# Four-layer gated cross-attention network: passes over head groups joined, softmax sums of pairs, fp32 products of two key tiles in one block, GpSimd adding all heads in layer 2, and another maximum in layer 3

### Which function is being tuned?

```python
# heads x width: layer 0 16x16 (masked, causal), layer 1 8x32, layer 2 16x64, layer 3 16x16
x = x + tanh(g_xattn[l]) * xattn_l(layernorm(x), ctx)      # l = 0..3
x = x + tanh(g_ffn[l])   * ffn_l(layernorm(x))
# xattn of layers 0 to 2, per head
a = softmax(q @ k.T * scale (+ masks), axis=keys); o = a @ v
# xattn of layer 3: the softmax runs over the heads
attn = softmax(scores, axis=heads); o = einsum('bhqk,bhkd->bhqd', attn, v)
```

### What was edited?

- Joint passes: the loops over pairs of groups go; all steps are written out (`STEPS = groups * TB`), and keys and values of the next group are loaded in turn into two slots. Nothing is made ahead of the last step any more.
- Blocks: the fp32 products of two key tiles (values and, in layer 1, ones) stand together after every second key tile's third head. The slots for exponentials become 3, 5 and 4 in layers 0, 1 and 2, those for queries 3 in layer 2.
- Sums of pairs (layer 1): for key tiles 0 to 9 GpSimd adds the exponentials of two key tiles, and TensorE multiplies the sum with ones.
- Layer 2: GpSimd adds all four heads.
- Layer 3: where the halves lie apart, VectorE reduces each half from PSUM and then the two results; ScalarE's copy goes.

```diff
-    POOL_HEADS = 3
-    E_SLOTS = 3 if beside else 2
+    paired = own_sum and not beside
+    E_SLOTS = 5 if paired else 4 if beside else 3
+    SUM_PAIRS = (KT - 3) // 2 if paired else 0
+    SUM_LAG = 4
...
-    Q_SLOTS = 4
-    STEPS = 2 * TB
-    more = groups > 2
-    PIECES = {1: {2: 0}, 2: {2: 0, 3: 1}, 3: {1: 0, 2: 1, 3: 2}}[taken]
+    Q_SLOTS = 3 if wide else 4
+    STEPS = groups * TB
+    VALUES_AFTER = 2
...
-    TILES_A_TURN = HG + len({3, *PIECES})
+    TILES_A_TURN = HG + 2
     STORES = {16: HG, 32: 1, 64: 2}[dh]
-    ahead_of = range(1, STEPS + (1 if more else 0))
+    ahead_of = range(1, STEPS)
...
+        e_pair = sb("e_pair", [P, 2, HG, TW]) if paired else None
...
-        with nc.Fori(0, groups // 2) as i, phase(
-                nc, "kv1_in", "kv0_in", "q_in0", "q_in1", "q_in2", "q_in3", "m_out", "m_in", "smax_ready", "smax_done",
+        with phase(
...
-            def accumulate(eng, s, kt, heads_, mine):
+            def accumulate(pool, s, kt):
 
                 kw = key_rows(kt)
-                eng.wait_ge(exp_done, scores_before(s, kt, HG))
+                pool.wait_ge(exp_done, scores_before(s, kt, HG))
                 if kt == 1 and s:
-                    eng.wait_ge(sum_done, s)
+                    pool.wait_ge(sum_done, s)
                 if kt > 1:
-                    eng.wait_ge(mine, accumulated(s, kt - 1))
+                    pool.wait_ge(acc_pool, accumulated(s, kt - 1))
                 t = s * KT + kt
-                a = acc[0:kw, heads_, :]
-                first = e_st[0:kw, (t - 1) % E_SLOTS, heads_, :] if kt == 1 else a
-                eng.tensor_tensor(a, first, e_st[0:kw, t % E_SLOTS, heads_, :], ALU.add).then_inc(mine, 1)
+                a = acc[0:kw, :, :]
+                first = e_st[0:kw, (t - 1) % E_SLOTS, :, :] if kt == 1 else a
+                pool.tensor_tensor(a, first, e_st[0:kw, t % E_SLOTS, :, :], ALU.add).then_inc(acc_pool, 1)
 
             if beside:
                 @block.gpsimd
                 def _(pool):
                     for s in range(STEPS):
                         for kt in range(1, KT):
-                            accumulate(pool, s, kt, slice(0, POOL_HEADS), acc_pool)
+                            accumulate(pool, s, kt)
+
+            if paired:
+                @block.gpsimd
+                def _(pool):
+                    for s in range(STEPS):
+                        for m in range(SUM_PAIRS):
+                            n, t = s * SUM_PAIRS + m, s * KT + 2 * m
+                            pool.wait_ge(exp_done, scores_before(s, 2 * m + 1, HG))
+                            if n >= 2:
+                                pool.wait_ge(pair_summed, n - 1)
+                            pool.tensor_tensor(e_pair[:, n % 2, :, :], e_st[:, t % E_SLOTS, :, :],
+                                               e_st[:, (t + 1) % E_SLOTS, :, :], ALU.add).then_inc(pair_added, 1)
+
+            def pairs_added(t):
+
+                s, kt = divmod(t, KT)
+                return s * SUM_PAIRS + min(kt // 2 + 1, SUM_PAIRS)
...
-                    if s + 2 < STEPS + (2 if more else 0):
-                        if s >= 3:
-                            sp.wait_ge(st_ready, (s - 2) * KT * HG)
+                    if s + 2 < STEPS:
+                        if s + 2 >= Q_SLOTS:
+                            sp.wait_ge(st_ready, (s + 3 - Q_SLOTS) * KT * HG)
                         load_q(sp, s + 2, group(s + 2), q_in[(s + 2) % Q_SLOTS])
-                    if s == TB and more:
-
-                        sp.wait_ge(st_ready, TB * KT * HG)
-                        load_k(sp, 0, group(STEPS), kv0_in)
-                        sp.wait_ge(pv_done, TB * KT)
-                        load_v(sp, 0, group(STEPS), kv0_in)
+                    ahead = group(s) + 1
+                    if s and s % TB == 0 and ahead < groups:
+
+                        sp.wait_ge(st_ready, s * KT * HG)
+                        load_k(sp, ahead % 2, ahead, kv_in[ahead % 2])
+                        sp.wait_ge(pv_done, s * KT)
+                        load_v(sp, ahead % 2, ahead, kv_in[ahead % 2])
...
                     if n == pv_banks:
+                        if kt < 2 * SUM_PAIRS:
+                            return
                         for j in range(HG):
-                            last = pe.matmul(C.ps[32 * j:32 * j + 32, SUM, :], C.ones32[0:kw, :], e[:, j, :], **flags)
+                            last = pe.matmul(C.ps[32 * j:32 * j + 32, SUM, :], C.ones32[0:kw, :], e[:, j, :], start=False,
+                                             stop=kt == KT - 1)
                     elif wide:
                         for j in (2 * n, 2 * n + 1):
                             last = pe.matmul(C.ps[64 * (j % 2):64 * (j % 2) + 64, PV + n, :], v[:, j, :], e[:, j, :], **flags)
                     else:
                         for j in range(HG):
                             last = pe.matmul(C.ps[32 * j:32 * j + columns, PV, :], v[:, j, :], e[:, j, :], **flags)
-                    if n == taken - 1:
+                    if n == taken - 1 or kt < 2 * SUM_PAIRS:
                         last.then_inc(pv_done, 1)
 
+                def pair_sum(s, m):
+
+                    n = s * SUM_PAIRS + m
+                    pe.wait_ge(pair_added, n + 1)
+                    for j in range(HG):
+                        last = pe.matmul(C.ps[32 * j:32 * j + 32, SUM, :], C.ones32[:, :], e_pair[:, n % 2, j, :], start=m == 0,
+                                         stop=False)
+                    last.then_inc(pair_summed, 1)
+
                 def sum_up(s):
 
                     pe.wait_ge(acc_pool, accumulated(s, KT - 1))
-                    pe.wait_ge(acc_dve, accumulated(s, KT - 1))
...
-                            if j in PIECES and kt:
-                                values(s, kt - 1, PIECES[j])
-                            elif j in PIECES and s:
-                                values(s - 1, KT - 1, PIECES[j])
+                            if j == VALUES_AFTER and kt % 2 == 0:
+                                key_tiles = [(s, kt - 2), (s, kt - 1)] if kt else [(s - 1, KT - 1)] if s else []
+                                for at, tile_of_keys in key_tiles:
+                                    for n in range(taken):
+                                        values(at, tile_of_keys, n)
+                                if 0 <= kt - SUM_LAG < 2 * SUM_PAIRS:
+                                    pair_sum(s, (kt - SUM_LAG) // 2)
                             if j == 3 and s and kt == 1 and beside:
                                 sum_up(s - 1)
-                            if j in PIECES or j == 3:
+                            if j >= VALUES_AFTER:
...
                             act.wait_ge(pv_done, before + 1)
+                            if paired:
+                                act.wait_ge(pair_added, pairs_added(before))
                             if beside:
-                                n = accumulated(*divmod(before, KT))
-                                act.wait_ge(acc_pool, n)
-                                act.wait_ge(acc_dve, n)
+                                act.wait_ge(acc_pool, accumulated(*divmod(before, KT)))
...
-                        if n in ADD_AT:
-                            accumulate(dve, s, ADD_AT.index(n) + 1, slice(POOL_HEADS, HG), acc_dve)
...
-                if not together(1):
-                    copy_half(1)
...
-                    if u + 2 < UNITS and not together(u + 2):
-                        copy_half(u + 2)
...
-                    dve.wait_ge(copied, apart_before(u) + 1)
-                    dve.tensor_tensor(m_pairs[0:kw], half_unit(u, 1), first_half[0:kw], ALU.max).then_inc(pairs_max, 1)
+                    for half in range(2):
+                        dve.wait_ge(s_psum, 2 * u + half + 1)
+                        dve.tensor_reduce(m_half[0:kw, half, :], half_unit(u, half).rearrange("p h q -> p q h"), AX.X,
+                                          ALU.max).then_inc(half_max, 1)
+                    halves[0] += 2
+                    dve.wait_ge(half_max, halves[0])
                     if u >= 2:
                         dve.wait_ge(less_max, 2 * (u - 1))
-                    dve.wait_ge(pairs_max, apart_before(u) + 1)
-                    dve.tensor_reduce(m, m_pairs[0:kw].rearrange("p h q -> p q h"), AX.X, ALU.max).then_inc(max_done, 1)
+                    dve.tensor_reduce(m, m_half[0:kw].rearrange("p a q -> p q a"), AX.X, ALU.max).then_inc(max_done, 1)
```

More of the change, by code:

```diff
@@ L1116, in _ @@
                 cut_maxima(dve, 0, 0, smax_done, m_step, mT_ready, mrow_ready, m_out, later_done)
-        with nc.Fori(0, groups // 2) as i, phase(
-                nc, "kv1_in", "kv0_in", "q_in0", "q_in1", "q_in2", "q_in3", "m_out", "m_in", "smax_ready", "smax_done",
+        with phase(
+                nc, "kv0_in", "kv1_in", "q_in0", "q_in1", "q_in2", "q_in3", "m_out", "m_in", "smax_ready", "smax_done",
```

(61 more changed lines are left out.)

### Where does the old version spend its time?

The page is one execution under the profiler, slowest core; times in us unless marked ns, Lnnn a source line. Parts: engine busy times, 40 slices in busy tenths (PEclk is TensorE's granted clock), DMA queues, the critical chain, the costliest instruction groups (busy, mean ns, idle before and its releaser), DMA issues. The chain is left out here.

```text
span 5391.7 us, 70743 instructions
## 1 busy us (share of the span) xinstructions
PE 4371.7 (81%) x26366; PEld 1851.5 (34%) x26378; DVE 3653.6 (68%) x5134; ACT 2269.0 (42%) x3417; POOL 1736.9 (32%) x1087
## 2 busy tenths in 40 slices
PE   6897996637899888798999899977996667666675
PEld 2332332313222336432222222234443444444443
DVE  7786887564777221247777677742227999999995
ACT  1776774302466412343555455521113344334442
POOL 0000000010000000004666566620005888888882
PEclk8998998869899999898999999988997888888887
DMA  3111010002100002233020202035001000000000
GB/s 128 28 29 30 13 29 25 0 0 60 41 16 8 22 5 100 90 144 80 21 51 21 52 21 51 21 131 88 14 2 35 6 9 9 8 9 6 9 6 19
DMA packets 200114, 193.55 MB, mean 36 GB/s; under 512 B 67785, under 2 KB 171681, under 8 KB 199156
## 3 DMA queue, kind: packets, MB, share of 16 engines
q1 hardware_dynamic: 195636, 180.92, 12.8%
q10 hardware_dynamic: 4160, 8.39, 0.4%
HBM read 122.71 MB, written 59.89 MB: 34 GB/s over the span
## 5 line engine op out<-in xcount | busy, mean ns | idle before, releaser
L1352 ACT ACTIVATE a2e_st<-ps,fp_cols 128x512 f32<-128x512 f32 (+1 forms) x832 | 533.8, 685 | 468.2 <-PE ps L1219 467.8
L1148 POOL TENSOR_TENSOR a2acc<-a2acc,a2e_st 128x1536 f32<-128x1536 f32 (+1 forms) x176 | 619.8, 3521 | 264.6 <-ACT a2e_st L1352 262.6
L1013 DVE TENSOR_REDUCE a2mx_part<-ps 128x1 f32<-128x512 f32 x1088 | 587.2, 569 | 173.3 <-PE ps L995 172.1
L2446 ACT ACTIVATE e_heads<-ps 128x1024 f32<-128x1024 f32 (+1 forms) x416 | 403.0, 1020 | 668.3 <-PE ps L2395 668.3
L2497 POOL TENSOR_TENSOR sum_a<-e_heads 128x1024 f32<-128x1024 f32 (+1 forms) x208 | 489.9, 2355 | 540.2 <-ACT e_heads L2446 539.8
L2501 POOL TENSOR_TENSOR sum_a<-sum_a 128x512 f32<-128x512 f32 (+5 forms) x624 | 508.8, 815 | 48.9
L1219 PE MATMUL ps<-a2q_st,a2k_st 128*128 128x512 f16 (+3 forms) x1664 | 484.1, 383 | 14.6 <-issue 9.5
L1013 DVE TENSOR_REDUCE a0mx_part<-ps 128x1 f32<-128x512 f32 (+1 forms) x816 | 424.5, 565 | 99.4 <-PE ps L995 95.8
L2480 DVE TENSOR_TENSOR e_heads<-e_heads,ps 128x2048 f32<-128x2048 f32 (+1 forms) x208 | 475.7, 2287 | 7.1
L2384 PE MATMUL ps<-q_heads,k_heads 96*128 96x128 bf16 (+1 forms) x3328 | 312.2, 252 | 192.5 <-ACT e_heads L2446 177.7
L1244 PE MATMUL ps<-a2e_st,a2v_st 128*64 128x512 f32 (+1 forms) x1664 | 450.2, 620 | 0.0
(11 more groups left out here) (379 smaller groups left out, 6710.0 us busy)
## 6 DMA issues: line engine op xcount, KB each, us to landing
w<-in_L_ffn_w SPq DMA_DIRECT2D x16, 1024.0 KB, 7.4
a2q_st<-scr_q SPq DMA_DIRECT2D x51, 256.0 KB, 4.6
a2k_st<-scr_k SPq DMA_DIRECT2D x12, 800.5 KB, 11.1
a2v_st<-scr_v SPq DMA_DIRECT2D x5, 1664.0 KB, 16.2
scr_k<-k_part SPq DMA_DIRECT2D x32, 256.0 KB, 2.4
scr_q<-q_part SPq DMA_DIRECT2D x32, 256.0 KB, 2.4
scr_o<-a2on SPq DMA_DIRECT2D x32, 256.0 KB, 2.2
attended<-scr_o ACTq DMA_DIRECT2D x4, 2048.0 KB, 23.3
```

Of the source, the lines that this page charges most:

```text
L1013: last = dve.tensor_reduce(to, src, AX.X, ALU.max)
L1148: eng.tensor_tensor(a, first, e_st[0:kw, t % E_SLOTS, heads_, :], ALU.add).then_inc(mine, 1)
L1352: last = act.activation(to, src, ACT.Exp, scale=exp_scale[0:kw, :])
L2446: act.activation(e_st[0:kw, u % E_SLOTS, HP * half:HP * half + HP, :], half_unit(u, half), ACT.Exp).then_inc(exp_done, 1)
```

### What were the times without the change?

| | us |
|---|---|
| median of 3 runs | 5399.21 (5395.94 to 5402.92) |
| the profiled execution, time | 5393.45 |
| its span in the trace | 5391.7 |
| granted TensorE clock, mean of the span | 0.899 |

### What happened to the run time?

| | before | changed |
|---|---|---|
| median, us | 5395.94 (5393.31 to 5402.92, 5 runs) | 5372.42 (5369.88 to 5375.73, 5 runs) |
| span of the profiled execution, us | 5391.7 | 5368.2 |

The account below looks back on a forecast made before the run. TensorE was taken to bound layers 0 to 2, VectorE layer 3. Sums of pairs 40, blocks 68, joint passes 60 and layer 3 15 made some 180 us; less a little, 5,225 us, 5,145 to 5,305 in 8 of 10 cases.

Parts of the forecast that it names:

- discount: Layers 0 to 2: VectorE and ScalarE are 70 to 80% busy, longer blocks starve then crowd them; a little taken off.
- That TensorE bounds the first three attentions: Steady stretches: TensorE busy 277 of 300 us in layer 0, 280.0 of 280 in layer 1, 447 of 450 in layer 2.
- That a longer block saves 0.12 us for each block merged: Layers 0 to 2: 0.09 us plus a little start-up saved per fp32 block merged; 19 + 37 + 12 us.
- Joint passes, 60 us in layers 0 and 2: Old pass boundaries: some 20 us saved each; unused maximum products of the last step: about 10 us each; together 60 us.
- Sums of pairs, 40 us in layer 1: Of 13 products with ones in each of 8 steps, 8 remain; at 1.0 us each, 40 us of TensorE go.
- GpSimd alone in layer 2, off the path: Layer 2: GpSimd needs 12 x 4.6 = 56 us of a 65 us step, so off the path, with little room.
- the slow add of 6.5 us: Strongest opposing case: GpSimd's 2048-element add takes 6.5 us, 16 steps last about 80 us instead of 66; time 5,470 us.
- Layer 3, 15 us: One unit in three: maximum takes 2.9 us instead of 1218 + 1901 ns; 69 x 0.2 = 15 us saved.

### Why was the prediction wrong?

The change was forecast to save some 180 us and, after a small discount, 174; it saved 24 (5395.94 to 5372.42 us). The main cause: the blocks of fp32 products, forecast to save 68 us, cost 72. With the blocks alone undone and everything else of the change kept, the kernel took 5300.5 us. The blocks cost mainly through VectorE's maxima: with half of the work on these left out, the same blocks no longer cost (5232.79 us with blocks, 5246.71 without).

- **That TensorE bounds the first three attentions** was right for the kernel before in layers 1 and 2: with half of VectorE's maxima left out its steps there moved from 51.7 to 51.1 and from 67.1 to 67.2 us (in layer 0 from 46.4 to 45.5). The step that failed was to go on counting in TensorE's time. TensorE alternates, in one order, between products that feed VectorE, products that feed ScalarE, and fp32 products that feed neither. With pieces of 1 us TensorE was busy for all of 280 us in layer 1; with blocks of 1.9 us in layer 0, 2.7 in layer 1 and 3.6 in layer 2 it was not. In layer 1 VectorE stood still for 1.85 us at every block and then needed some 6 us for its maxima of two key tiles (a pair), during which TensorE waited for it: 8.02 us a pair (8.26 before the change), where 6.93 were enough with the maxima halved.
- **That a longer block saves 0.12 us for each block merged** had the right sign: in layer 1 two key tiles' values and a pair's sum took TensorE 2.80 us in one block, entry included, instead of 3.27 in three, 0.24 for each block merged. With full maxima none of it reached the end: a step with blocks was longer in all three layers. With the maxima halved, the blocks shortened layer 2's step from 65.8 to 63.5 us, 0.12 for each of the 19.5 blocks merged in it, while layers 0 and 1 still lost 11.5 and 18.5 us, more than half of it in their last steps.
- **The discount** was the step where this was seen and not priced: the prediction called VectorE and ScalarE 70 to 80% busy (in the windows of the three layers VectorE is 74 to 83%, ScalarE 53 to 75%), said that longer blocks starve and then crowd them, and took off less than 10 us without working out for how long they would starve. A share of busy time says nothing about how long an engine can be left without work. What waits in PSUM lasts at most as long as its tiles take: 3 x 0.68 = 2.0 us for VectorE's maxima in layer 1, against a block of 2.7. In layer 0, where four tiles could last 2.7 us, VectorE ran dry for 0.5 to 0.7 us at blocks of 1.9, so this bound alone doesn't tell that a block is short enough.
- **Joint passes, 60 us in layers 0 and 2,** were about right: with the blocks undone the stretch of layer 0 ends 30 us earlier, with no other saving in it, and that of layer 2 is 34 us shorter, GpSimd's wider add included. The products that nobody uses are 64 for each layer, not 68.
- **Sums of pairs, 40 us in layer 1,** were mis-sized: with the blocks undone the stretch of layer 1 is 14 us shorter. Once five of 13 products with ones were gone, VectorE was the next limit: with full maxima and without blocks the sums of pairs shorten the step from 51.7 to 49.5 us, with halved maxima from 51.1 to 47.5. Some 1.4 us of each step is a new wait of another kind (last section).
- **GpSimd alone in layer 2, off the path,** held: 12 adds of 4.52 us (4.6 were forecast) are 54 us of a 66 us step, and with the blocks undone the steps take 65.7 us in their steady run both there and in the kernel before. So the slow add of 6.5 us that was to lengthen 16 steps from 66 to 80 us didn't come; on 5,225 us that would have made 5,449, not the 5,470 given. At the stage's end TensorE waits 9.2 us for GpSimd's last sum instead of 2.1, which the forecast lacked.
- **Layer 3, 15 us,** held: its maximum in the split units takes 2850 ns instead of 3119, 69 x 0.27 = 18.6 us (the forecast's 69 x 0.2 is 14, its own rows give 69 x 0.22 = 15), and its stretch, in which those 7 us of layer 2's end lie too, is 14 us shorter, although the granted clock there fell from 0.83 to 0.78.

What remains open: how much of the loss in the last steps of layers 0 and 1 (7.7 and 9.2 us with blocks) belongs to ScalarE and how much to the lower clock. In layer 1's last step TensorE waits 8.4 us for ScalarE with blocks and 1.4 without, but no run changed ScalarE's work alone.

### What carries over to other kernels?

When an engine that works in order feeds others through a few tiles in turn (a ring), work that feeds nobody should come in short pieces. Before such pieces are merged to save their start-up, compare the merged length with what the ring holds at most, tiles times the time for one, for every engine fed: a piece that is longer lets that engine run dry, as the blocks of 2.7 us did in layer 1. A piece that is shorter may do so too, as in layer 0 here. When TensorE's work is cut, ask which engine is next. To see whether an engine has become the limit, leave out half of its work in both kernels and compare the steps.

### What did the runs show of the hardware that was not expected?

An add on GpSimd held up a tiny instruction on VectorE. With the blocks undone, the final cut of the maxima in layer 1 (128 x 16 elements, TENSOR_SCALAR) runs while GpSimd adds a pair. VectorE's and GpSimd's timelines there:

```profile
1552.87 0.22 DVE L1031 TENSOR_REDUCE a1mx<-a1mx_part 128x16 f32<-128x64 f32 x1
1553.13 1.69 DVE L1033 TENSOR_SCALAR a1m_parts<-a1mx 128x16 f16<-128x16 f32 x1
1554.85 0.18 DVE L1035 SCALAR_TENSOR_TENSOR a1mrest<-a1mx,a1m_parts 128x16 f32<-128x16 f32 x1
```

```profile
1550.25 4.53 POOL L1172 TENSOR_TENSOR a1e_pair<-a1e_st 128x2048 f32<-128x2048 f32 x1 [3.06 <-ACT a1e_st L1381]
```

It takes 1.69 us, and ends at 1554.82, as GpSimd's add does at 1554.78; where no add runs, the same instruction takes 0.174 us. Seven of the layer's eight steps show the same, each time with an end 0.03 to 0.04 us after the add's. TensorE's next transpose waits 1.39 us for the maxima that are cut there. The Trainium skill, "SBUF — State Buffer", section "Who interferes with whom", says that VectorE and GpSimd share one pair of SBUF ports, that an instruction of one holds it to its end while the other waits, that tensor_scalar is one of the VectorE operations that can need the pair, and that on trn2 tensor_reduce never does; the trace agrees on the wait, and on the reductions as far as it shows them, from PSUM: in layer 2 of the changed kernel, where GpSimd is busy 82% of the time, the 514 reductions of 512 columns that lie wholly inside one of its adds take 0.68 us on average, the other 254 0.69.
